# Column attention in tiles of eight positions, with one norm in place of two and the later weights issued during compute

## The chip, the cores and the metric

The kernel runs on one core of one Trainium2 chip. The metric is the device time of one launch in microseconds (us). The engines that matter here are TensorE (PE in the rows; its weight loads are shown apart as PEld), VectorE (DVE), ScalarE (ACT), GpSimd (POOL) and SyncE (SP), which issues the transfers of weights.

## The reference

The program is a tower of nine layers on h of 128 sequences x 128 positions x 64 features. The change is in the first two of them, and in when the weights of the others are fetched.

```python
h = W[x] + pe                                   # token embedding and positions
h = h + L0_attn(_layernorm(h), ...)             # the column attention
h = h + L0_ffn(_layernorm(h), ...)              # eight experts, and seven more layers behind

def L0_attn(m, gamma, beta, Wq, Wk, Wv, Wg, bg, Wo, bo):   # N = L = 128, D = 64, H = 8, C = 32
    mn = (m - mean(m)) * rsqrt(var(m) + EPS) * gamma + beta
    q, k, v = mn @ Wq, mn @ Wk, mn @ Wv         # each (N, L, H, C)
    g = sigmoid(mn @ Wg + bg)
    att = einsum('slhc,tlhc->sth', q, k) * scale          # sequences attend to sequences;
    att = softmax(att, axis=1)                            # the sum runs over all positions l
    o = einsum('sth,tlhc->slhc', att, v) * g
    return o @ Wo + bo
```

The input of the attention is a norm of a norm: `_layernorm(h)` first, and the attention's own norm behind it.

## The kernel before

Sequences lie on the 128 partitions. `column_scores` walks over the positions in 32 tiles of G = 4 (512 columns): GpSimd gathers the four rows of the embedding for each sequence (`gather`, L319), VectorE adds the table of positions twice (L260 into the residual `hs`, L261 into `embedded`) and forms the statistics of the first norm (`norm_stats`, L152 to L157), GpSimd raises the variance to -1/2 (`power`, L306), VectorE scales (L275), and the same is done again for the second norm. TensorE turns the result (L368), multiplies by Wq and Wk (L376), turns queries and keys head by head (L388), and adds the products over 4 positions x 32 channels to the scores of the eight heads (L397), which stay in `acc`. `column_softmax` runs once. `column_values` walks over the 32 tiles again: values and gates (L538), the attention's product (L545), the gate (L484), a turn (L555), the output projection (L564) and the residual (L498, L500).

Each engine has its own program; the order on each is written by hand. `in_order` takes a list of pieces with lags and runs its steps in a loop of two tiles; `sweep_wide` does the same for the wider tiles of the later layers (W = 8 positions, 16 tiles). Engines wait for one another by semaphores alone. An fp32 product is two instructions on TensorE, a transpose is one.

`build` sets the order of the stages. `load_weights` issues every transfer of its layers on SyncE's queue in one block; the next block begins when all engines have come to its end. The transfers are waited for later, by `await_loads`. In the kernel before, the weights of layers L0, C and L1 are issued ahead of the column attention and those of G, H, E and F between the column attention and the experts of layer L0 (`moe_layer`).

Of the kernel before, what the change touches and what calls it, by code (L numbers as in the profile page):

```python
# [17 lines left out]
P = 128  # L18
B = 128
# [148 lines left out]

def loads_A(nc, S, A, sb, load, zeroed):
    q = "L0_attn_"  # L170
    wqk = sb("A_wqk", [D, 2 * HD])
    load(wqk[:, 0:HD], A[q + "Wq"][:, :])
    load(wqk[:, HD:2 * HD], A[q + "Wk"][:, :])
    wvg = sb("A_wvg", [D + 1, 2 * HD])
    zeroed.append(wvg)
    load(wvg[0:D, 0:HD], A[q + "Wv"][:, :])
    load(wvg[0:D, HD:2 * HD], A[q + "Wg"][:, :])
    load(wvg[D:D + 1, HD:2 * HD], A[q + "bg"].rearrange("(a n) -> a n", a=1))
    load(sb("A_wo", [P, 2, D])[:], A[q + "Wo"].rearrange("(u p) d -> p u d", p=P))
    load(sb("A_bo", [P, D])[:, :], A[q + "bo"].rearrange("(a n) -> a n", a=1).to_broadcast([P, D]))  # L180
# [4 lines left out]
    load(sb("A_ids", [P, T], I32)[:, :], A["x"][:, :])  # L185


def column_attention(nc, S, A):


    h, ident = S["h"], S["ident"]
    SCALE = 1.0 / float(np.sqrt(CH)) / float(np.sqrt(T))
    with ExitStack() as ctx:
# [3 lines left out]
        sem = ctx.enter_context(semaphores(nc, "A"))  # L197

        hs = sb("hs", [P, T, D])
        mnT = sb("mnT", [D, T * B])  # L200
# [3 lines left out]
        acc = acc_ctx.enter_context(nc.psum_tensor("A_acc", [P, NH, P], F32))  # L204
        column_scores(nc, S, A, hs, mnT, acc)
        column_softmax(nc, S, acc, attT, SCALE)
        acc_ctx.close()
        column_values(nc, S, hs, mnT, attT)
# [3 lines left out]
def column_scores(nc, S, A, hs, mnT, acc):  # L212

    ident = S["ident"]
    with ExitStack() as ctx:
# [8 lines left out]
        xc = sb("xc", [P, G, D])  # L224
        sq = sb("sq", [P, G, D])
        total, var, rstd = sb("total", [P, G]), sb("var", [P, G]), sb("rstd", [P, G])
        xn = sb("xn", [P, 2, G, D])
        xT = sb("xT", [D, 2, COLS])
        table = S["h"]
        ids, rows = sb("ids", [P, 2, G], I32), sb("rows", [P, 2, G, D])  # L230
        embedded = sb("embedded", [P, G, D])
        gathered, table_in, summed = map(sem, ("gathered", "table_in", "summed"))
        qk = sb("qk", [P, 2, 2 * NH, G, CH])
        qkT = sb("qkT", [P, 2, 2 * NH, P])
        zero = sb("zero", [1, P])
        xT_ps = ps("xT_ps", [P, G // 2, P])
        tok_ps = ps("tok_ps", [P, 2, 2 * HD])
        turn_ps = ps("turn_ps", [P, 2, 4, P])
        stats_chain, var_ready, rstd_ready, xn_ready = sem("stats_chain"), sem("var_ready"), sem("rstd_ready"), sem("xn_ready")
        xT_ps_ready, xT_ready, kept = sem("xT_ps_ready"), sem("xT_ready"), sem("kept")  # L240
        tok_ps_ready, tok_a, tok_d = sem("tok_ps_ready"), sem("tok_a"), sem("tok_d")
        turn_ready, turned_a, turned_d = sem("turn_ready"), sem("turned_a"), sem("turned_d")
        scored, consts_set = sem("scored"), sem("consts_set")

        with nc.Block() as block:
            @block.sync
            def _(sp):
                sp.dma_start(table[:].rearrange("p t d -> p (t d)"),
                             A["positions"].rearrange("t d -> (t d)").rearrange("(a n) -> a n", a=1).to_broadcast([P, T * D])).then_inc(table_in, 16)
                sp.wait_ge(table_in, 16)  # L250

            @block.vector
            def _(dve):
# [3 lines left out]
                def embed(n, p):  # L257
                    dve.wait_ge(gathered, (n + 1) * G * 16)
                    here = table[:, bass.ds(n * G, G), :]
                    nc.vector.tensor_tensor(hs[:, bass.ds(n * G, G), :], rows[:, p, :, :], here, ALU.add)  # L260
                    nc.vector.tensor_tensor(embedded[:, :, :], rows[:, p, :, :], here, ALU.add).then_inc(summed, 1)  # L261
                    dve.wait_ge(summed, n + 1)

                def stats(m, n, p):

                    chain = Chain(dve, stats_chain, n * 2 + m, 4)
                    x = embedded[:, :, :] if m == 0 else xn[:, p, :, :]
                    norm_stats(dve, nc, chain, x, xc[:, :, :], sq[:, :, :], total[:, :], var[:, :]).then_inc(var_ready, 1)
                    chain.end()

                def scaled(m, n, p):
                    dve.wait_ge(rstd_ready, n * 2 + m + 1)
                    if m == 0:
                        wait_reuse(dve, xT_ps_ready, n - 1)
                    nc.vector.tensor_tensor(xn[:, p, :, :], xc[:, :, :], bc(rstd[:, :], D), ALU.mult).then_inc(xn_ready, 1)  # L275
                    dve.wait_ge(xn_ready, n * 2 + m + 1)

                def between(n, p):
                    scaled(0, n, p)
                    stats(1, n, p)  # L280

                def tokens(u):
                    def piece(n, p):
                        dve.wait_ge(tok_ps_ready, n * G + 2 * u + 2)
                        if u == 0:
# [2574 lines left out]
```

## Time and profile before

| | us |
|---|---|
| median of 3 runs | 5554.44 |
| lowest and highest | 5547.77, 5556.25 |
| the profiled execution's own time | 5556.88 |
| its span, first to last instruction | 5555.2 |
| TensorE busy | 4634.4 |
| VectorE busy | 3661.0 |
| ScalarE busy | 2924.1 |
| GpSimd busy | 2523.8 |

The mean granted clock of TensorE over the span was 0.881 of full speed. The profiled execution was 1.7 us longer than its span, and 2.4 us above the median of the runs. Busy times of engines overlap, so they do not add up to the span; what a stage costs is read from its place in time.

### The profile page before, as it was taken

Reading aid. Unit: us, or ns where it says so; the run is one execution under the profiler, and the core shown is the slowest. Engines: PE = TensorE matmul, PEld = TensorE weight load, DVE = VectorE, ACT = ScalarE, POOL = GpSimd, SP = SyncE. Lnnn points to the kernel's source line nnn. Section 1 sums busy time; section 2 is a strip of 40 time slices with the busy share of each in tenths; the row PEclk is TensorE's granted clock in tenths of the full one; section 3 lists DMA queues with packets and bytes.
Section 4 is the critical chain, followed back from the end, with each engine's and each line's share of the span. In section 5 each row is a group of like instructions: output and inputs, shape, how many; then the busy total and the mean of one; then the engine's idle time right before and its main releaser. Section 6 shows DMA issues by size and latency. Waiting matters only on the chain. (4 is left out here: it accounts for less than half of the span.)

```text
span 5555.2 us, 80577 instructions
## 1 busy us (share of the span) xinstructions
PE 4634.4 (83%) x24790; PEld 2294.3 (41%) x24790; DVE 3661.0 (66%) x5335; ACT 2924.1 (53%) x4729; POOL 2523.8 (45%) x2287
## 2 busy tenths in 40 slices
PE   5888958878888879989786898888888888888697
PEld 2456732224555522255554333333333333333232
DVE  4665536666676767655543688888888888887433
ACT  1222225546566634411132677777777777777254
POOL 3551000004555511100021688888888888888300
PEclk9888979998999999955566799999999999999799
DMA  1000010000000000000000233333333333333001
GB/s 57 10 11 2 0 27 0 0 4 2 2 2 2 2 1 0 0 0 0 0 0 0 100 130 129 129 137 129 129 129 130 129 129 135 131 129 140 13 0 30
DMA packets 77632, 292.21 MB, mean 53 GB/s; under 512 B 36178, under 2 KB 40350, under 8 KB 44574
## 3 DMA queue, kind: packets, MB, share of 16 engines
q1 hardware_dynamic: 73374, 285.78, 14.2%
q0 software_dynamic: 4096, 4.20, 0.4%
q8 instruction: 109, 1.79, 0.1%
q14 instruction: 53, 0.43, 0.0%
HBM read 283.66 MB, written 6.29 MB: 52 GB/s over the span
## 5 line engine op out<-in xcount | busy, mean ns | idle before, releaser
L2112 POOL TENSOR_TENSOR G_state<-G_state,G_c_wide 128x512 f32<-128x512 f32 x1024 | 1294.2, 1281 | 370.3 <-DVE G_state L2023 362.2
L2023 DVE TENSOR_TENSOR_SCAN G_state<-G_decay_ps,G_drive 128x512 f32<-128x512 f32 x1024 | 1200.1, 1206 | 139.9 <-ACT G_decay_ps L2201 139.6
L2352 PE MATMUL G_y_ps<-G_state,ident 128*128 128x512 f32 x2048 | 1090.0, 639 | 17.7 <-DVE G_mixed L2006 16.8
L2213 ACT COPY G_drive<-G_drive_ps 128x512 f32<-128x512 f32 x1024 | 597.4, 584 | 189.9 <-PE G_drive_ps L2342 107.6
L2352 PEld LDWEIGHTS G_y_ps<-G_state,ident 128*128 128x128 f32 x2048 | 343.9, 194 | 451.4 <-issue 324.1
L2342 PE MATMUL G_drive_ps<-G_diag,G_duT 32*128 32x256 f32 x4096 | 326.3, 437 | 173.6 <-ACT G_drive L2213 170.8
L2201 ACT ACTIVATE G_decay_ps<-G_dt,G_af 128x508 f32<-128x508 f32 x512 | 351.4, 686 | 87.5 <-DVE G_state L2023 85.0
L2201 ACT ACTIVATE G_decay_ps<-G_dt,G_ab 128x508 f32<-128x508 f32 x512 | 354.3, 692 | 71.9 <-DVE G_state L2023 71.9
L2342 PEld LDWEIGHTS G_drive_ps<-G_diag,G_duT 32*128 32x128 f32 x4096 | 202.6, 202 | 387.9 <-ACT G_drive L2213 369.8
L1174 POOL TENSOR_TENSOR C_e<-C_e 128x512 f32<-128x512 f32 x128 | 163.0, 1274 | 304.0 <-ACT C_e L1234 303.4
L817 DVE TENSOR_TENSOR L0m_hid<-L0m_hid,L0m_cw_ps 128x1024 f32<-128x1024 f32 x128 | 156.2, 1220 | 135.6 <-PE L0m_cw_ps L956 107.5
L1240 ACT COPY C_eT<-C_eT_ps 128x512 f32<-128x512 f32 x256 | 150.8, 589 | 168.9 <-PE C_eT_ps L1313 168.7
L1313 PE MATMUL C_eT_ps<-ident,C_e 128*128 128x128 f32 x1024 | 171.5, 291 | 71.9 <-ACT C_eT L1240 71.6
L850 POOL TENSOR_TENSOR L0m_rstd<-L0m_var,neg_half 128x8 f32<-128x8 f32 x16 | 26.2, 1636 | 437.6 <-DVE L0m_var L741 437.6
L897 ACT ACTIVATE L1m_hid<-L1m_hid_ps,L_ffn_b 128x1024 f32<-128x1024 f32 x128 | 142.6, 1114 | 156.4 <-PE L1m_hid_ps L934 156.2
L817 DVE TENSOR_TENSOR L1m_hid<-L1m_hid,L1m_cw_ps 128x1024 f32<-128x1024 f32 x128 | 156.2, 1220 | 100.0 <-PE L1m_cw_ps L956 92.5
L897 ACT ACTIVATE L0m_hid<-L0m_hid_ps,L_ffn_b 128x1024 f32<-128x1024 f32 x128 | 142.4, 1114 | 145.8 <-PE L0m_hid_ps L934 145.4
L2631 DVE TENSOR_TENSOR H_two<-H_two,H_w_pair 128x1024 f32<-128x1024 f32 x64 | 78.4, 1225 | 193.9 <-ACT H_two L2660 193.9
L1104 DVE TENSOR_REDUCE C_top<-C_s_ps 128x8 f32<-128x1024 f32 x128 | 156.2, 1221 | 74.2 <-PE C_s_ps L1302 74.2
L1542 POOL TENSOR_TENSOR E_rstd<-E_var,neg_half 128x4 f32<-128x4 f32 x32 | 32.2, 1006 | 358.3 <-DVE E_var L157 358.3
L376 PE MATMUL As_tok_ps<-A_wqk,As_xT 64*128 64x512 f32 x256 | 166.5, 782 | 10.1 <-ACT As_xT L334 9.3
L1313 PEld LDWEIGHTS C_eT_ps<-ident,C_e 128*128 128x128 f32 x1024 | 111.5, 144 | 144.8 <-ACT C_eT L1240 99.3
(439 smaller groups left out, 9394.1 us busy)
## 6 DMA issues: line engine op xcount, KB each, us to landing
G_c_wide<-G_c_rows SPq DMA_DIRECT2D x256, 1024.0 KB, 4.6
h<-in_positions_dram SPq DMA_DIRECT2D x1, 4096.0 KB, 13.0
out_dram<-h SPq DMA_DIRECT2D x1, 4096.0 KB, 20.7
As_rows<-in_L_tok_W_dram,As_ids POOLq DMA_INDIRECT x128
G_c_rows<-G_low SPq DMA_DIRECT2D x64, 32.0 KB, 4.5
L_ffn_w<-in_L_ffn_W_dram SPq DMA_DIRECT2D x6, 256.0 KB
C_alibi<-in_alibi_dram SPq DMA_DIRECT2D x1, 464.0 KB, 3.1
H_w<-in_L_ffn_W_dram SPq DMA_DIRECT2D x2, 128.0 KB
```

Of the source, the lines that this page charges most:

```text
L376: nc.tensor.matmul(tok_ps[:, g % 2, :], xT[:, p, g * P:(g + 1) * P], S["A_wqk"][:, :], start=True, stop=True).then_inc(tok_ps_ready, 1)
L817: nc.vector.tensor_tensor(hid[:, e % 4, :, :], hid[:, e % 4, :, :], cw_ps[:, :, :], ALU.mult).then_inc(gated, 1)
L897: nc.scalar.activation(hid[:, e % 4, :, :], hid_ps[:, e % 2, :, :], ACT.Gelu, bias=b1[:, e:e + 1]).then_inc(hid_ready, 1)
L1104: nc.vector.tensor_reduce(top[:, r, :, :], s_ps[:, :, r, :, :], X, ALU.max).then_inc(top_ready, 1)
L1174: nc.gpsimd.tensor_tensor(e64[:, :, :, :], e[:, q % 2, r, :, :, 0:64], e[:, q % 2, r, :, :, 64:128], ALU.add).then_inc(e64_ready, 1)
L1313: ins = nc.tensor.transpose(eT_ps[:, j, :], e[:, q % 2, r, j, u, :], ident[:, :])
L2023: nc.vector.tensor_tensor_scan(state[:, slot % RING, :], decay_ps[:, slot % 2, :, :].rearrange("p g t -> p (g t)"), drive[:, slot // HALF ...
L2112: nc.gpsimd.tensor_tensor(here, here, c_wide[:, slot // QUAD % 2, slot % QUAD, :], ALU.mult).then_inc(weighted, 1)
L2201: nc.scalar.activation(decay_ps[:, slot % 2, :, 1:], dt[:, k * (1 + p), :].rearrange("p (g t) -> p g t", g=G)[:, :, 1:], ACT.Exp, scale=S[ ...
L2213: nc.scalar.copy(dst, src).then_inc(drive_copied, 1)
L2342: ins = nc.tensor.matmul(drive_ps[:, b, (g % 2) * HALF * BLK:(g % 2 + 1) * HALF * BLK], duT[rows, k, g, :], diag[rows, k, g, side * HALF:( ...
L2352: nc.tensor.matmul(y_ps[:, :], ident[:, :], state[:, slot % RING, :], start=(s == 0), stop=(s == NST - 1)).then_inc(summed, 1)
```

## The change

All of it is in the column attention and in the loading. Names of the changed kernel are those of the lines with a +.

- Tiles have W = 8 positions (16 tiles, `sweep_wide`). Two positions' features fill the 128 partitions, so that weights are kept twice (`A_wq` and so on, rows 0 to 63 and 64 to 127).
- The two norms become one: variance times (1+EPS)/D plus EPS squared. The two adds of the table become one (`x`), ScalarE copies it to `hs`, and ScalarE squares.
- Queries and keys come out of the projection already turned (weights stationary), so that the turns of L388 go; a product of the scores then takes one position and one head, 32 rows, four of them at four row groups of the array.
- GpSimd takes the gathers' indices straight from `A_ids`, with no copy and no drain, in a program without a loop; its copy into `mnT` goes to ScalarE.
- In the values, gates come out turned, with their bias in ScalarE's activation; the attention's result is copied, turned and gated on the way out of PSUM; `bo` is added on GpSimd.
- `load_weights(hold=True)` issues nothing; `issue_loads` issues what is pending in the block of `column_scores` (behind the table of positions) and in that of the first `moe_layer`.

```diff
@@ column_scores, SyncE and GpSimd
                 sp.dma_start(table[:].rearrange("p t d -> p (t d)"),
                              A["positions"].rearrange("t d -> (t d)").rearrange("(a n) -> a n", a=1).to_broadcast([P, T * D])).then_inc(table_in, 16)
+                issue_loads(sp, S["pending"])
                 sp.wait_ge(table_in, 16)
...
+            def _(pool):
+                for n in range(WIDE + 1):
+                    if n < WIDE:
+                        if n >= 2:
+                            pool.wait_ge(embedded, n - 1)
+                        for g in range(W):
+                            nc.gpsimd.indirect_dma_start(
+                                out=rows[:, n % 2, g, :], out_offset=None, in_=A["L0_tok_W"][:, :],
+                                in_offset=bass.IndirectOffsetOnAxis(ap=S["A_ids"][:, n * W + g:n * W + g + 1].bitcast(U32), axis=0),
+                            ).then_inc((gathered_even, gathered_odd)[n % 2], 16)
+                    if n >= 1:
+                        pool.wait_ge(var_ready, n)
+                        nc.gpsimd.tensor_tensor(rstd[:, :], var[:, :], S["neg_half"][:, :], ALU.pow).then_inc(rstd_ready, 1)
@@ column_scores, VectorE
+                def embed(n, p):
+                    dve.wait_ge((gathered_even, gathered_odd)[p], (n + (2 - p)) * (W * 8))
+                    wait_reuse(dve, kept, n)
+                    nc.vector.tensor_tensor(x[:, :, :], rows[:, p, :, :], table[:, bass.ds(n * W, W), :], ALU.add).then_inc(embedded, 1)
...
+                def empty(k, n, p):
+                    dve.wait_ge(filled, 4 * n + k + 1)
+                    wait_reuse(dve, scored, (n - 1) * 4)
+                    nc.vector.tensor_copy((qT, kT)[k // 2][:, p, k % 2, 1, :, :], ring_ps[:, 1, :, :]).then_inc(emptied_d, 1)
+
+                def slot(_, n, p):
+                    if isinstance(n, int) and n == -1:
+                        embed(0, 0)
+                        variance(0)
+                        scaled(0)
+                    if inside(n):
+                        empty(0, n, p)
+                    if inside(n + 2):
+                        embed(n + 2, p)
+                    if inside(n):
+                        empty(1, n, p)
+                    if inside(n + 2):
+                        variance(n + 2)
+                    if inside(n):
+                        empty(2, n, p)
+                        empty(3, n, p)
+                    if inside(n + 2):
+                        scaled(n + 2)
@@ column_scores, ScalarE
+                def square(n):
+                    act.wait_ge(xc_ready, n + 1)
+                    wait_reuse(act, summed, n)
+                    nc.scalar.activation(sq[:, :, :], xc[:, :, :], ACT.Square).then_inc(sq_ready, 1)
+                    nc.scalar.copy(hs[:, bass.ds(n * W, W), :], x[:, :, :]).then_inc(kept, 1)
...
+                    if inside(n):
+                        empty(0, n, p)
+                    if inside(n + 2):
+                        square(n + 2)
+                    if inside(n):
+                        empty(1, n, p)
+                    if inside(n + 1):
+                        normed(n + 1, 1 - p)
+                    if inside(n):
+                        empty(2, n, p)
+                        empty(3, n, p)
@@ column_scores, TensorE
+                def project(k, n, p):
+                    if k == 0:
+                        pe.wait_ge(xT_ready, n + 1)
+                    wait_reuse(pe, emptied_a, 4 * n + k)
+                    wait_reuse(pe, emptied_d, 4 * n + k)
...
+                def scores(q, n, p):
...
+                    for r in range(2):
+                        for u in range(2):
+                            for j in range(4):
+                                head = slice(j * CH, (j + 1) * CH)
+                                ins = nc.tensor.matmul(acc[:, j, u, :], qT[head, p, u, r, q, :], kT[head, p, u, r, q, :],
+                                                       start=False, stop=True, skip_group_check=True)
@@ column_values, ScalarE
+                def copy_o(u, n):
+                    act.wait_ge(o_ready, 2 * n + u + 1)
+                    wait_reuse(act, turned, 4 * n - 2 + 2 * u)
+                    nc.scalar.copy(o[:, u, :, :, :].rearrange("p g j c -> p j g c"), o_ps[:, :, :, :]).then_inc(o_copied, 1)
@@ column_values, TensorE
+                def gates(u, n, p):
+                    if u == 0:
+                        pe.wait_ge(v_a, 2 * n + 2)
+                        pe.wait_ge(v_d, 2 * n + 2)
+                    else:
+                        pe.wait_ge(g_done, 2 * n + 1)
@@ moe_layer
+            @block.sync
+            def _(sp):
+                issue_loads(sp, S["pending"])
@@ load_weights
-    def load(dst, src):
-        loads.append((dst, src))
+    def load(dst, src, later=False):
+        (held if hold or later else loads).append((dst, src))
...
+def issue_loads(sp, pending):
+    for dst, src, held_loaded in pending:
+        sp.dma_start(dst, src).then_inc(held_loaded, 16)
@@ build
-        first = load_weights(nc, S, A, ["first", "A"])
-        early = load_weights(nc, S, A, ["L0", "C", "L1"])
+        first, values_loaded = load_weights(nc, S, A, ["first", "A"])
+        _, early = load_weights(nc, S, A, ["L0", "C", "L1"], hold=True)
         await_loads(nc, first)
-        column_attention(nc, S, A)
-        later = load_weights(nc, S, A, ["G", "H"])
+        column_attention(nc, S, A, values_loaded)
+        S["pending"] = []
+        _, later = load_weights(nc, S, A, ["G", "H"], hold=True)
```

GpSimd's program in the scores, before, is this in the loop, for one tile of four positions (`As_ids` is the copy of the indices, `As_rows` the gathered rows):

```order
L306 TENSOR_TENSOR As_rstd<-As_var,neg_half 128x4
L316 ISA
L316 COPY As_ids<-A_ids 128x4
L319 DMA As_rows<-in_L_tok_W_dram,As_ids 128x64 x4
L311 ISA
L311 COPY A_mnT<-As_xT 64x512
L305 REGISTER_ALU
L306 TENSOR_TENSOR As_rstd<-As_var,neg_half 128x4
```

In the changed kernel it begins like this, and goes on with eight gathers and a power for each tile of eight positions:

```order
L250 DMA As_rows<-in_L_tok_W_dram,A_ids 128x64 x16
L256 ISA
L256 TENSOR_TENSOR As_rstd<-As_var,neg_half 128x8
L250 DMA As_rows<-in_L_tok_W_dram,A_ids 128x64 x8
L256 TENSOR_TENSOR As_rstd<-As_var,neg_half 128x8
```

One power stands where four stood for the same eight positions, and the power of a tile now stands behind the gathers of the next tile.

TensorE's program in the scores, before, is this for one tile of four positions (`As_tok_ps` queries and keys, `As_turn_ps` their turns, `A_acc` the scores; an x counts products, not instructions):

```order
L368 MATMUL As_xT_ps<-ident,As_xn 128x128 x2
L388 MATMUL As_turn_ps<-ident,As_qk 128x128 x8
L376 MATMUL As_tok_ps<-A_wqk,As_xT 128x512 x2
L388 MATMUL As_turn_ps<-ident,As_qk 128x128 x8
L376 MATMUL As_tok_ps<-A_wqk,As_xT 128x512 x2
L397 MATMUL A_acc<-As_qkT 128x128 x8
```

And in the changed kernel for one tile of eight positions (`As_ring_ps` holds one projection at a time):

```order
L370 MATMUL As_ring_ps<-As_xT,A_wq 128x512 x2
L381 MATMUL A_acc<-As_kT,As_qT 128x128 x16
L370 MATMUL As_ring_ps<-As_xT,A_wq 128x512 x2
L381 MATMUL A_acc<-As_kT,As_qT 128x128 x16
L359 MATMUL As_xT_ps<-ident,As_xn 128x128 x4
L370 MATMUL As_ring_ps<-As_xT,A_wk 128x512 x2
L381 MATMUL A_acc<-As_kT,As_qT 128x128 x16
L370 MATMUL As_ring_ps<-As_xT,A_wk 128x512 x2
L381 MATMUL A_acc<-As_kT,As_qT 128x128 x16
```

For eight positions 32 turns are gone, and 64 products of the scores with 32 rows each stand where 16 with 128 rows stood.

SyncE's queue, before, around the start of the column attention (`h` holds the table of positions there; weights of L0, L1 and C stand at the dots, 38 transfers in all):

```order
L2765 DMA A_beta<-in_L_attn_beta_dram 64x1 x2
L2765 DMA A_ids<-in_x_dram 128x128
L2765 DMA L_ffn_w<-in_L_ffn_W_dram 64x8x128
...
L2765 DMA C_wo<-in_L_attn_Wo_dram 128x2x64
L2765 DMA C_bo<-in_L_attn_bo_dram 128x64
L248 DMA h<-in_positions_dram 128x8192
```

And in the changed kernel:

```order
L2829 DMA ident<-in_ident_dram 128x128
L2829 DMA A_ids<-in_x_dram 128x128
L2829 DMA A_wq<-in_L_attn_Wq_dram 64x256 x2
L2829 DMA A_wk<-in_L_attn_Wk_dram 64x256 x2
L2829 DMA A_gamma<-in_L_attn_gamma_dram 64x1 x2
L2829 DMA A_beta<-in_L_attn_beta_dram 64x1 x2
...
L238 DMA h<-in_positions_dram 128x8192
L2837 DMA part_experts<-in_part_experts_dram 128x8
L2837 DMA rev<-in_rev_dram 128x8
L2837 DMA A_wv<-in_L_attn_Wv_dram 64x256 x2
```

Ten transfers stand ahead of the table where 15 and then 38 stood, and the weights of the values and of the layers L0, C and L1 behind it.

## Rows read from the trace of the kernel before

**Rows 1.** Stages: window, length, busy PE, PEld, DVE, ACT, POOL (instructions), clock, DMA, GB/s.
```profile
45.63:458.71 413.08, 331.85 (x1344) 201.30 (x1344) 249.92 (x576) 110.77 (x192) 211.56 (x251) 0.85 0.05 10
471.80:736.28 264.48, 260.29 (x1536) 191.84 (x1536) 144.04 (x288) 67.80 (x160) 18.71 (x31) 0.97 0.00 0
749.31:793.22 43.91, 0.00 (x0) 0.00 (x0) 0.49 (x2) 0.00 (x0) 0.00 (x0) 0.54 0.36 83
793.22:1250.00 456.78, 370.23 (x1653) 120.44 (x1654) 293.10 (x633) 223.55 (x242) 27.81 (x17) 0.91 0.01 2
```

**Rows 2.** Timeline of POOL in the scores: start, duration, what, idle before.
```profile
263.94 1.11 POOL L319 DMA_INDIRECT As_rows<-in_L_tok_W_dram,As_ids  x1 [1.15 <-issue]
265.36 0.94 POOL L319 DMA_INDIRECT As_rows<-in_L_tok_W_dram,As_ids  x1 [0.30 <-issue]
...
268.81 0.61 POOL L311 COPY A_mnT<-As_xT 64x512 f32 x1
```

**Rows 3.** Timeline of DVE and of PE at the same place.
```profile
270.48 0.43 DVE L275 TENSOR_TENSOR As_xn<-As_xc,As_rstd 128x256 f32<-128x256 f32 x1 [4.00 <-POOL As_rstd L306]
...
270.96 0.44 PE L368 MATMUL As_xT_ps<-ident,As_xn 128*128 128x128 f32 x2 [2.91 <-DVE As_xn L275]
```

**Rows 4.** A stretch of three us behind that wait, columns as in group 1.
```profile
274.00:277.00 3.00, 3.00 (x6) 1.00 (x5) 1.12 (x2) 0.58 (x1) 1.83 (x3) 0.50 0.00 0
```

**Rows 5.** Timeline of the start: SyncE's issues (SPq) and the first add.
```profile
10.88 0.65 SPq L2765 DMA_DIRECT2D L_ffn_w<-in_L_ffn_W_dram  x1
...
30.96 0.47 SPq L2765 DMA_DIRECT2D C_bo<-in_L_attn_bo_dram  x1
32.21 0.33 SPq L248 DMA_DIRECT2D h<-in_positions_dram  x1
...
45.63 0.42 DVE L260 TENSOR_TENSOR A_hs<-As_rows,h 128x256 f32<-128x256 f32 x1 [13.16 <-DMA As_rows<-in_L_tok_W_dram,As_ids]
```

**Rows 6.** Timeline of SyncE's issues between the attention and the experts, first and last.
```profile
751.12 0.33 SPq L2765 DMA_DIRECT2D G_eye<-in_block_eye_dram  x1
...
791.97 0.29 SPq L2765 DMA_DIRECT2D F_route<-in_L_ffn_route_id_dram  x1
```

**Rows 7.** Timeline of PE in the values, one tile of four positions.
```profile
491.45 1.88 PE L538 MATMUL Av_vg_ps<-A_wvg,Av_xs 65*128 65x512 f32 x4
493.17 1.04 PE L555 MATMUL Av_turn_ps<-ident,Av_og 128*128 128x128 f32 x8
...
495.76 1.90 PE L564 MATMUL Av_y_ps<-A_wo,Av_ogT 128*128 128x64 f32 x16
497.49 2.00 PE L545 MATMUL Av_o_ps<-Av_v,A_attT 128*128 128x128 f32 x16
499.33 0.59 PE L538 MATMUL Av_vg_ps<-A_wvg,Av_xs 65*128 65x512 f32 x1
```

**Rows 8.** Timeline of PE in the later layer C, whose products are at row groups.
```profile
1509.64 1.12 PE L1302 MATMUL C_s_ps<-C_kT,C_qT 32*128 32x128 f32 x32
1510.69 0.66 PE L1313 MATMUL C_eT_ps<-ident,C_e 128*128 128x128 f32 x4
1511.27 1.13 PE L1367 MATMUL C_ring_ps<-C_wv,C_xT 64*128 64x256 f32 x8
1512.34 0.66 PE L1313 MATMUL C_eT_ps<-ident,C_e 128*128 128x128 f32 x4
```

**Rows 9.** Groups by line, shapes apart: count, busy, mean ns, idle before.
```profile
L850 POOL TENSOR_TENSOR L0m_rstd<-L0m_var,neg_half 128x8 f32<-128x8 f32 x16 | 26.2, 1636 | 437.6 <-DVE L0m_var L741 437.6
L287 DVE COPY As_qk<-As_tok_ps 128x512 f32<-128x512 f32 x64 | 44.0, 687 | 63.2 <-PE As_tok_ps L376 62.9
L343 ACT COPY As_qk<-As_tok_ps 128x512 f32<-128x512 f32 x64 | 37.4, 585 | 77.0 <-PE As_tok_ps L376 77.0
L897 ACT ACTIVATE L0m_hid<-L0m_hid_ps,L_ffn_b 128x1024 f32<-128x1024 f32 x128 | 142.4, 1114 | 145.8 <-PE L0m_hid_ps L934 145.4
```

**Rows 10.** Waits of PE in layer C: total, times, longest.
```profile
PE C_s_ps L1292 <- issue: 8.9, 5, 2.0
```

More of the change, by code:

```diff
@@ new lines, in slot @@
+                def slot(_, n, p):
+                    if isinstance(n, int) and n == -1:
+                        turn(0)
+                    for k in range(4):
+                        if k == 2 and inside(n + 1) and not (isinstance(n, int) and n == -1):
+                            turn(n + 1)
+                        if inside(n):
+                            project(k, n, p)
+                        if inside(n - 1):
+                            scores(k, n - 1, 1 - p)
+                sweep_wide(pe, slot, 1)
@@ new lines, in output, with slot @@
+                def output(n):
+                    dve.wait_ge(y_ready, n + 1)
+                    x = hs[:, bass.ds(n * W, W), :]
+                    nc.vector.tensor_tensor(x, x, y_ps[:, :, :], ALU.add).then_inc(y_used, 1)
+                def slot(_, n, p):
+                    if inside(n + 1):
+                        empty(0, n + 1, 1 - p)
+                    if inside(n - 1):
+                        output(n - 1)
+                    if inside(n + 1):
+                        empty(1, n + 1, 1 - p)
+                    if inside(n):
+                        gate(0, n, p)
+                        gate(1, n, p)
@@ new lines, in add_bo, with slot @@
+                def add_bo(n):
+                    pool.wait_ge(y_used, n + 1)
+                    x = hs[:, bass.ds(n * W, W), :]
+                    nc.gpsimd.tensor_tensor(x, x, mid(S["A_bo"][:, :], W), ALU.add).then_inc(bo_done, 1)
+                def slot(_, n, p):
+                    if isinstance(n, int) and n == -1:
+                        fetch(0, 0)
+                    if inside(n + 2):
+                        fetch(n + 2, p)
+                    if inside(n - 1):
+                        add_bo(n - 1)
@@ L516, in _ @@
+                sweep_wide(pool, slot, 1)
             @block.scalar
             def _(act):
[L518 to L528 removed]
@@ new lines, in gates @@
+                def gates(u, n, p):
+                    if u == 0:
+                        pe.wait_ge(v_a, 2 * n + 2)
+                        pe.wait_ge(v_d, 2 * n + 2)
+                    else:
+                        pe.wait_ge(g_done, 2 * n + 1)
+                    for r in range(2):
+                        half = slice(r * D, (r + 1) * D)
+                        ins = nc.tensor.matmul(ring_ps[:, r, :], S["A_wg"][half, u * P:(u + 1) * P], xs[half, p, :, :], start=True, stop=True)
+                    ins.then_inc(g_filled, 1)
@@ new lines, in turn, with output @@
+                def turn(u, n):
+                    pe.wait_ge(o_copied, 2 * n + u + 1)
+                    for half in range(2):
+                        wait_reuse(pe, gated, 4 * n + 2 * u + half - 1)
+                        for g in range(half * 4, half * 4 + 4):
+                            ins = nc.tensor.transpose(oT_ps[:, g, :], o[:, u, g, :, :].rearrange("p j c -> p (j c)"), ident[:, :])
+                        ins.then_inc(turned, 1)
+                def output(n):
+                    pe.wait_ge(gated, 4 * n + 4)
```

424 lines of the change are left out of this document (180 added, 244 removed).

## The prediction

> **What bounds the kernel now.** I read the stages first, then the timeline of each engine inside a stage, then the groups by line for prices. The change touches four stretches, and each has another limit. Up to the first add at 45.63 nothing computes: SyncE issues 38 transfers of later layers, 0.54 us each (10.88 to 31.43), before it comes to the table of positions, and the first add follows the table's issue by 13.4 us [rows 5]. The scores take 413.1 us, with TensorE busy for 332 of them at a mean clock of 0.85 [rows 1]. No engine is full there. VectorE waits 4.00 us for GpSimd's power, and TensorE waits 2.91 us behind it [rows 3]: it is a chain over three engines, run through twice for two norms. The values take 264.5 us, 260 of them with TensorE busy at clock 0.97 [rows 1]: that stage is TensorE's own. Then 43.9 us follow with every engine idle [rows 1], while SyncE issues from 751.12 to 792.26 [rows 6]. Only the last two numbers could be read from the shares of busy time; the first two are waits.
>
> **The start.** Ahead of the table go 5 of the 15 transfers of the first block and all 38 of the second, so 43 x 0.54 = 23.2 us [rows 5]. What was covered before is the landing of the last of the ten that stay. No row shows a small transfer alone; they are 0.39 MB, and the table, 4.2 MB, took 13.4 us, so 0 to 1.3 us in proportion. I take 1.3, since a transfer also has a start. Gain 21.9. The first gathers start with the table, as before. The displaced issues run behind the table while GpSimd gathers; they need some 28 us of the stage's 200, and the values need theirs only at its end.
>
> **The scores.** I price one tile of eight positions on each engine.
> - GpSimd: four gathers took 263.94 to 268.81, 4.87 us; four more at 0.94 + 0.30 make 9.84 [rows 2]. One power of eight columns is 1.64 [rows 9]. From the power to the next gather I take 0.35: at least the 0.30 between gathers, at most the 1.15 that stood behind copy and drain [rows 2]. Together 11.85. Copy, drain, one of two powers and the copy into `mnT` are gone.
> - TensorE, at full clock: 32 instructions of 32 rows took 1.05 us (1509.64 to 1510.69), and a projection in two row halves 1.07 for the same number of columns (1511.27 to 1512.34); four turns took 0.58 [rows 8]. One tile is 0.58 + 4 x 1.07 + 4 x 1.05 = 9.06.
> - VectorE: nine operations of 512 elements at 0.69 and one small, 6.4. ScalarE: eight at some 0.6, 4.8 [rows 9].
>
> These overlap, but `ring_ps` holds one projection, so each waits for both copies out of the one before. I walked one tile: projection 0 ends at 1.07 and is emptied by 1.8; VectorE's embed takes 1.85 to 4.0; ScalarE squares and copies until 5.3 and empties projection 1 until 5.9; projection 2 starts then, 1.1 us later than TensorE could. The tile takes 10.15. That is below GpSimd's 11.85, so **GpSimd's gathers set the pace**, and TensorE is idle for 2.8 us in a tile, in gaps below 1.7.
>
> The sum from the table's issue: two tiles of gathers 9.84 + 0.3 + 9.84, the first power 1.7, fourteen periods of 11.85 (165.9), then what is left when the gathers end: scale 0.7, tile 13 9.1, tile 14 9.3, tile 15 8.4, the last products 4.2. That is 219.3, or 205.9 from the first add. I add 3 for a cold start and for instructions that come late at the loop's end; layer C's much longer loop lost 8.9 us in five times [rows 10], and 0 to 10 are the ends. Gain 413.1 - 208.9 = 204.2.
>
> On the changes of row groups inside a tile: four turns take 0.58 where eight in one mode took 0.87 (7.88 less the other pieces), so 0.14 us goes at each change [rows 7, 8]. The page "TensorEngine Tiling (Array Packing)" of the Trainium skill, Key Properties, says that changing the mode drains TensorE, which speaks against small packed products between full ones. The trace agrees, at 0.14 us; the prices above hold it already, and without it the eight changes in a tile of the values would cost 8 x 0.14 x 16 = 18 us less, and the scores nothing less, since GpSimd paces them.
>
> **Softmax.** The last copy is halved over two engines (-0.5), one more block is waited in (+0.9), a memset of 0.9 goes. I take 0, within 1 either way.
>
> **The values.** A tile of four takes 491.45 to 499.33, 7.88 us: two projections of 1.72, output 1.73, attention 1.84, turns 0.87 [rows 7]; eight positions take 15.76. After: the attention's 16 instructions have 256 columns, half of 0.43, so 3.44; values and gates in row halves 4 x 1.07 = 4.28; turns 1.74; output 3.46; four entries into row halves 0.56. Sum 13.5. One wait is added: the second half of the gates goes into `ring_ps` only when ScalarE has done both sigmoids of the first, 1.2 us, against 1.0 of turns in front of it. I take 0.25, so 13.75. Behind that waiting product on TensorE stand the next attention and all the tile's output. ScalarE: two copies of 1024 at 1.11 and six of 512, 5.8; VectorE 4.9 [rows 9]; neither is near the 13.75. Sixteen tiles are 220; fill and drain were 264.5 - 32 x 7.88 = 12.3, and 14 with longer tiles. Gain 30.5.
>
> **The idle stretch.** 41.1 us of issues move into the experts of layer L0 [rows 6], which last 457 us with DMA busy for 0.01 [rows 1] and have no work on SyncE. Their weights are needed three layers later. If that cover were gone the 41 would come back. What stays is 2.8 us for the blocks' ends, and 0.4 for memsets. Gain 40.7.
>
> **Sum.** 21.9 + 204.2 + 30.5 + 40.7 = 297.3. The profiled span of 5555.2 becomes 5257.9, with 1.7 around it 5259.6; the runs' median lies 2.4 below the profiled execution, so 5257.
>
> **The rivals.**
> 1. *Hand-overs set the pace.* For it: the walk leaves only 1.7 us, and the embed waits for gathers that must land within 3 us of their issue (the power, a scale and one copy lie between). If a tile takes 13 to 15 us, 14 x 1.2 to 14 x 3.2 come on top: 5274 to 5302. Against it: VectorE's long wait there names the power, not a gather [rows 3].
> 2. *TensorE falls to the lower clock.* For it: behind the 2.91 us wait the clock was 0.50, the lower of the two levels (1.2 of 2.4 GHz) [rows 3, 4]. At that level a tile takes 18.1 + 0.8 = 18.9, longer than GpSimd's. In all tiles: 7.05 x 14 + 18 = 117, so 5374; in half of them 5316. Against it: my gaps stay below 1.7, and TensorE would then be busy all the time. The page "TensorE: Matmul & The Clock Gate" of the Trainium skill, The HAM clock gate, says that "the default state is throttled, and activity releases the throttle"; the trace agrees by that 0.50 behind an idle TensorE.
> 3. *The row groups do not run side by side.* Then scores cost 128 x 0.115 = 14.7 and projections 6.9, a tile 22.2: 10.35 x 14 + 36 = 181, and 43 in the values, so 5481. Against it: 1.05 us for 32 instructions is 0.033 each, where full ones took 0.115 [rows 7, 8].
> 4. *The gathers get dearer* (the other side). Indices come from a column of `A_ids`, 128 words apart, in place of four packed ones. All 128 gathers are on the path, so the gain is gone when each costs 297 / 128 = 2.3 us more, 3.6 in place of 1.24; at 4.0 the time is 5610. Against it: nothing in GpSimd's rows depends on the packing that I can see, and nothing but the offsets changes.
> 5. *The gathers get cheaper*: without the 0.30 between them GpSimd's period is 9.7, the walk's 10.15 decides, and 1.7 x 14 go: 5233.
>
> **How the numbers follow.** Forecast, 5240 to 5274: 0.61. Rival 1: 0.17. Rival 2: 0.13, a third of it below 5310. Rival 3: 0.03. Rival 4: 0.02. Rival 5: 0.04. The range from 5238 to 5310 takes in the forecast, rival 1 and the low third of rival 2, together 0.82. It leaves out 5233 and the long tails. A measurement of this kernel tells 0.2% (11 us) from no change. Only rival 4, beyond its point, is slower: 0.02; within 0.2% I leave 0.01; faster 0.97.
>
> **What the changed profile would show.** Right: the first add near 24 us; GpSimd's rows in the scores without a wait but for its own issue, powers 11.85 us apart; the last score product near 233; 13.7 us from one attention to the next in the values; some 3 us from the last copy of the turned `h` to the experts' first memset, and the issues of G, H, E and F under the experts. Wrong: a wait of GpSimd for the variance in each tile (rival 1), clocks of 0.5 to 0.8 in the scores (rival 2), 0.115 us between products of 32 rows (rival 3), gathers of another duration (rivals 4 and 5). I would be wrong by much only if the stage of the scores is paced by something that I did not price.

## The result, and the profile after

The changed kernel takes 5248.84 us (median of 4 runs, 5245.54 to 5254.68), the kernel before beside it 5551.48: a ratio of 0.9456, 95% interval 0.9439 to 0.9472. The forecast was 5257, in a range of 5238 to 5310. The profiled execution took 5250.48, of which the span is 5248.7.

The stages of the changed kernel, with the columns of [rows 1]: the scores, the softmax, the values, the turn of `h` and the stretch without work.

```profile
26.10:234.20 208.10, 164.05 (x2368) 96.73 (x2368) 98.42 (x160) 75.04 (x128) 144.35 (x131) 0.96 0.15 27
234.20:246.20 12.00, 1.98 (x10) 1.57 (x8) 5.79 (x6) 1.64 (x2) 0.66 (x2) 0.69 0.00 1
246.20:483.40 237.20, 225.42 (x1408) 164.72 (x1408) 73.11 (x112) 92.63 (x129) 29.29 (x31) 0.97 0.00 0
483.40:495.54 12.14, 10.60 (x64) 10.44 (x64) 5.53 (x8) 4.68 (x8) 0.00 (x0) 0.86 0.01 1
495.54:498.24 2.70, 0.00 (x0) 0.00 (x0) 0.49 (x2) 0.00 (x0) 0.00 (x0) 0.98 0.00 0
```

Against [rows 1], stage by stage, predicted and found:

| | before | after | gain | forecast |
|---|---|---|---|---|
| up to the first add | 45.63 | 26.10 | 19.5 | 21.9 |
| scores | 413.1 | 208.1 | 205.0 | 204.2 |
| softmax | 13.1 | 12.0 | 1.1 | 0 |
| values | 264.5 | 237.2 | 27.3 | 30.5 |
| turn of `h` | 13.0 | 12.1 | 0.9 | 0 |
| idle stretch | 43.9 | 2.7 | 41.2 | 40.7 |
| sum | | | 295.0 | 297.3 |

The two spans differ by 306.5, the medians by 302.6, for the profiled execution before lay 5.4 above its median and the one after 1.6. Of the difference of the spans, 11.5 us came from code that the change does not touch; the last section finds them.

The timeline of the start answers to [rows 5].

```profile
9.04 0.33 SPq L238 DMA_DIRECT2D h<-in_positions_dram  x1
...
9.87 1.20 POOL L250 DMA_INDIRECT As_rows<-in_L_tok_W_dram,A_ids  x1 [9.38 <-issue]
...
18.86 0.94 POOL L250 DMA_INDIRECT As_rows<-in_L_tok_W_dram,A_ids  x1 [0.30 <-issue]
...
26.10 0.69 DVE L266 TENSOR_TENSOR As_x<-As_rows,h 128x512 f32<-128x512 f32 x1 [16.68 <-DMA As_rows<-in_L_tok_W_dram,A_ids]
```

The first add comes 17.1 us behind the table's issue, not 13.4. The table is not what came late. Its transfer, before and then after (size, us from issue to landing):

```profile
h<-in_positions_dram SPq DMA_DIRECT2D x1, 4096.0 KB, 13.0
h<-in_positions_dram SPq DMA_DIRECT2D x1, 4096.0 KB, 13.3
```

It had landed more than 3 us before the add; what was left to wait for were the gathered rows. A tile of eight needs eight gathers, the eighth ends at 19.80, and the add comes only 6.3 us later. With the later weights ahead of the table (run 1) it is 3.2 us, and the add follows the table's issue by 14.0; with four gathers a tile and the weights behind the table (run 12) the add follows by 13.9. So it took both, the eight gathers and the weights beside them. The sum lost nothing by it, for GpSimd issued the gathers of two tiles until 30 us in any case.

GpSimd in the scores, one period, beside [rows 2].

```profile
103.60 1.68 POOL L256 TENSOR_TENSOR As_rstd<-As_var,neg_half 128x8 f32<-128x8 f32 x1
105.46 1.44 POOL L250 DMA_INDIRECT As_rows<-in_L_tok_W_dram,A_ids  x1 [0.18 <-issue]
...
115.78 1.68 POOL L256 TENSOR_TENSOR As_rstd<-As_var,neg_half 128x8 f32<-128x8 f32 x1
```

From power to power it is 12.18 us, against 11.85 in the forecast; no row waits for another engine. All of GpSimd's waits in the scores, before and then after (total, times, longest), say the same:

```profile
POOL As_rstd L306 <- DVE As_var L157: 130.4, 33, 10.2
POOL As_rows L319 <- issue: 63.6, 124, 1.1
```

```profile
POOL As_rows L250 <- issue: 33.6, 116, 0.3
POOL As_rstd L256 <- DVE As_var L278: 5.0, 1, 5.0
```

### The profile page after: what moved, and what is told of

It is laid out like the page before. It is cut to its first block and busy times, and to the rows that moved or that the text cites. A ratio compares the mean times of both kernels' runs of the same rounds, so it can differ in the third digit from the quotient of the medians.

```text
span 5248.7 us, 80506 instructions
## 1 busy us (share of the span) xinstructions
PE 4400.7 (84%) x25690; PEld 2135.2 (41%) x25690; DVE 3438.8 (66%) x4741; ACT 2909.3 (55%) x4634; POOL 2475.9 (47%) x2175
## 3 DMA queue, kind: packets, MB, share of 16 engines
q8 instruction: 115, 1.88, 0.2%
## 5 line engine op out<-in xcount | busy, mean ns | idle before, releaser
L2415 PE MATMUL G_y_ps<-G_state,ident 128*128 128x512 f32 x2048 | 1102.3, 645 | 17.7 <-DVE G_mixed L2069 17.2
L913 POOL TENSOR_TENSOR L0m_rstd<-L0m_var,neg_half 128x8 f32<-128x8 f32 x16 | 26.2, 1636 | 371.4 <-DVE L0m_var L804 371.4
L1171 DVE TENSOR_TENSOR C_e<-C_s_ps,C_top 128x1024 f32<-128x1024 f32 x128 | 156.8, 1225 | 21.7 <-DVE C_top L1167 19.2
```

Source lines behind the costliest of these rows:

```text
L1171: nc.vector.tensor_tensor(e[:, q % 2, r, :, :, :], s_ps[:, :, r, :, :], bc(top[:, r, :, :], T), ALU.subtract).then_inc(shifted, 1)
L2415: nc.tensor.matmul(y_ps[:, :], ident[:, :], state[:, slot % RING, :], start=(s == 0), stop=(s == NST - 1)).then_inc(summed, 1)
```

## Experiments

Times are medians beside the kernel before on the same chip; "stage" is read from each run's trace.

**1 and 2. The loading undone, in two halves.** Before `await_loads(nc, first)` (run 1), or before `await_loads(nc, early)` (run 2):

```
+        with nc.Block() as block:
+            @block.sync
+            def _(sp):
+                issue_loads(sp, S["pending"])
+        S["pending"] = []
```

> The changed kernel, with the later weights issued ahead of the table of positions again, in a block of their own. 48 issues of 0.54 us go ahead, 26 us. Theory (the stretch up to the last score product is paced by GpSimd from its first gather on): everything shifts by 26 to 28 us, first gather near 37, last score product near 261, time near 5276. Rival A (the landing of the table decides): the first add goes from 26.1 to 9.04 + 27 + 13.4 = 49.5, so 23.4 us. Rival B (the issues were hidden before as well): no change, 5249.

> The changed kernel, with the weights of G, H, E and F issued in a block of their own between attention and experts again. Theory (SyncE's issues stand alone there, 42 us): every engine idles for some 41 us more before the experts' first memset, time near 5290. Rival (the experts wait for something else there, or pay under the new cover what they save here): 5249 to 5265.

Run 1: 5274.64, 25.8 us more. GpSimd's first gather, the first add and the last score product, by tile:

```profile
L250 POOL DMA_INDIRECT As_rows<-in_L_tok_W_dram,A_ids x128: 940/950/1445, 36.1 to 225.6; - x128
L266 DVE TENSOR_TENSOR As_x<-As_rows,h x16: 680/681/693, 49.2 to 229.4; 128x512 f32<-128x512 f32 x16
...
L381 PE MATMUL A_acc<-As_kT,As_qT x2048: 268/270/577, 82.9 to 258.9; 32*128 32x128 f32 x187
```

The first gather moved by 26.2, the first add by 23.1 and the last product by 25.0 (it was at 233.9). That lies between the theory and rival A and does not part them; rival B is out. Run 2: 5287.34, 38.5 more; the experts' first memset goes from 498.24 to 538.4, 40.2 us. The 42 us under the experts cost nothing there: from that memset to layer C's first product of `kT` and `qT` it is 477.6 us with them and 474.0 without, but also 474.2 with them in run 4.

**3. The values of before.** `column_values` of the kernel before on the new scores, with its own weights, and in its fetch:

```
+                    for r in range(2):
+                        ins = nc.gpsimd.tensor_copy(xs[0:D, p, :].rearrange("d (q r t) -> d q r t", r=2, t=P)[:, :, r, :],
+                                                    mnT[r * D:(r + 1) * D, bass.ds(n * 2, 2), :])
```

> The changed kernel with the values of the kernel before: tiles of four, one 65-row projection with the bias as a row, gates before the turn; fetched from the new layout in two copies. Theory (that stage is TensorE's own in both forms, 7.88 us a tile of four against 14.12 of eight): the stage goes from 237 to 264 us, time near 5276; the prediction's term was 30.5, so 5279. Rival (the stage's gain is not TensorE's, or GpSimd's two copies of each tile stand on the path): more than 15 us away from that.

5288.93, 40.1 more. The stage, columns as above:

```profile
246.00:511.70 265.70, 260.25 (x1536) 191.84 (x1536) 144.30 (x289) 68.59 (x161) 25.30 (x64) 0.97 0.00 0
```

The stage is 28.5 us longer, and the experts start at 527.6, 29.4 later: the theory's size. The other 11 us are again in untouched code (last section).

**4, 5 and 12. What paces the scores.** Run 4 takes the power from GpSimd; run 5 gives it a second one; run 12 is run 4 with half the gathers, so it leaves out part of the lookup.

```
-                        nc.gpsimd.tensor_tensor(rstd[:, :], var[:, :], S["neg_half"][:, :], ALU.pow).then_inc(rstd_ready, 1)
...
+                    nc.vector.reciprocal(rstd[:, :], root[:, :]).then_inc(rstd_ready, 1)
...
+                    nc.scalar.activation(root[:, :], var[:, :], ACT.Sqrt).then_inc(root_ready, 1)
```

```
+                        nc.gpsimd.tensor_tensor(spare[:, n - 1, :], two[:, :], S["neg_half"][:, :], ALU.pow)
```

```
-                        for g in range(W):
+                        for g in range(W // 2):
```

> The changed kernel with the power taken off GpSimd: a square root on ScalarE and a reciprocal on VectorE. Theory (GpSimd's gathers and power set the pace of the scores, 12.2 us a tile): GpSimd keeps 8 gathers at 1.25, a tile falls to 10.2 to 10.6, where TensorE and its hand-overs are next, so 1.6 to 2.0 x 15 = 24 to 30 us less, 5219 to 5225. Rival 1 (the hand-overs between TensorE, ScalarE and VectorE set the pace): the chain is as long as before or longer, a tile stays at 12 or more, 5245 to 5260. Rival 2 (TensorE at the lower clock in part of each tile is what lasts): a tile near 11.5, 5238.

> The changed kernel with a second power of 128x8 on GpSimd in each tile, of constants into a spare tile that nobody reads. Theory (GpSimd sets the pace of the scores): a tile grows by one power, 1.65 us, from 12.2 to 13.85, and the time by 16 x 1.65 = 26, to 5275. Rival (hand-overs or TensorE set the pace and GpSimd has room): 5249 to 5255.

> The kernel with the root on ScalarE, and only four of the eight gathers in each tile: the other four positions use the rows of the first four, so that part of the lookup is left out. It shows what is behind GpSimd. Theory (the prediction's walk: hand-overs around the one ring leave TensorE's tile at 10.15, as long as eight gathers): a tile stays at 9.5 to 10.1, 0 to 10 us less than with all gathers, 5215 to 5225. Rival (TensorE's own 9.06 is reached): a tile at 9.1, 14 us less, 5211.

Run 4: 5224.67 (ratio to before 0.9415, 0.9395 to 0.9435), last score product 28.2 us earlier: the theory's 24 to 30. GpSimd has only gathers left. TensorE's waits in 100 us of the scores, after and then run 4:

```profile
PE As_ring_ps L370 <- DVE As_qT L288: 12.6, 8, 2.0
PE As_ring_ps L370 <- ACT As_qT L329: 4.0, 5, 0.9
```

```profile
PE As_ring_ps L378 <- ACT As_qT L333: 7.5, 10, 1.0
```

The 2 us once a tile were VectorE standing at the power with `qT` behind it; they went with it. Run 5: 5264.29, last score product 16.5 later. Right in direction, but 1.2 us a tile instead of 1.65: GpSimd got 0.4 back, as its first gather shows:

```profile
111.95 1.64 POOL L259 TENSOR_TENSOR As_spare<-As_two,neg_half 128x8 f32<-128x8 f32 x1
112.00 0.69 DVE L287 TENSOR_TENSOR As_xn<-As_xc,As_rstd 128x512 f32<-128x512 f32 x1 [2.63 <-POOL As_rstd L258]
...
113.76 1.03 POOL L252 DMA_INDIRECT As_rows<-in_L_tok_W_dram,A_ids  x1 [0.18 <-issue]
```

That gather took 1.44 where VectorE's scale ran beside it, and 1.03 here, where the scale ran beside the spare power. Run 12: 5218.51, a tile still takes 10.0 us, and now GpSimd waits:

```profile
POOL As_rows L251 <- DVE As_x L264: 54.7, 10, 6.5
```

So the walk through the hand-overs (10.15 in the prediction) and eight gathers (10.0) end together: run 4 has reached both. Run 4 alone also takes a hand-over between GpSimd and VectorE away; run 5, whose spare power nobody waits for, shows that it is GpSimd's own time that counts.

**6. The order of the score products.**

```
-                    for r in range(2):
-                        for u in range(2):
-                            for j in range(4):
+                    for j in range(4):
+                        for r in range(2):
+                            for u in range(2):
```

> The changed kernel with the score products in another order: the four products of one row group stand behind one another, where neighbours had lain in different row groups. Theory (products of 32 rows cost a quarter only where the neighbour lies in another row group): most of the 128 products of a tile go from 0.033 us towards 0.115, TensorE's tile grows by 7.9 to 10.5 us to 18 to 20.5 and takes over from GpSimd, so 95 to 135 us more, 5345 to 5385. Rival (the order does not matter): 5249; then the gain of TensorE lies in the number of rows alone.

5361.93, 113 more. TensorE is busy for 288.9 of the 290 us from 60 to 350, at clock 1.00:

```profile
167.74 2.82 PE L381 MATMUL A_acc<-As_kT,As_qT 32*128 32x128 f32 x32
170.48 1.13 PE L370 MATMUL As_ring_ps<-As_xT,A_wq 64*128 64x512 f32 x4
```

From 167.74 to 170.48 for 32 instructions (16 products), 0.086 each, against 0.034 in the changed kernel:

```profile
111.42 1.17 PE L381 MATMUL A_acc<-As_kT,As_qT 32*128 32x128 f32 x32
112.52 1.13 PE L370 MATMUL As_ring_ps<-As_xT,A_wk 64*128 64x512 f32 x4
```

The page "TensorEngine Tiling (Array Packing)" of the Trainium skill, Key Properties, says that different tiles of the array can run matmuls in parallel; here they did so with neighbours in the queue in different row groups, and much less with neighbours in one. In the new order neighbours also go to the same accumulator, `acc[:, j]`; this run does not part the two.

**7, 10, 11 and 9. One norm, or the gathers' place?** Run 7 is the kernel before with one norm. It fell short, and so the next three were made. Run 10 is the kernel before with both norms and the gathers ahead of the powers, run 11 has both edits, and run 9 is the changed kernel with the powers first again.

```
+        return nc.vector.tensor_scalar(var, total, (1.0 + EPS) / D, EPS * EPS, ALU.mult, ALU.add)
...
-                               (2, tokens(1)), (1, lambda n, p: scaled(1, n, p))], TILES)
+                               (2, tokens(1))], TILES)
...
-                in_order(pool, [(1, power(0)), (0, gather), (2, keep), (1, power(1))], TILES)
+                in_order(pool, [(1, power(0)), (0, gather), (2, keep)], TILES)
```

```
-                    wait_reuse(pool, summed, n)
+                    wait_reuse(pool, summed, n - 1)
...
-                        ).then_inc(gathered, 16)
+                        ).then_inc((gathered_even, gathered_odd)[p], 16)
...
-                in_order(pool, [(1, power(0)), (0, gather), (2, keep), (1, power(1))], TILES)
+                in_order(pool, [(0, gather), (1, power(0)), (2, keep), (1, power(1))], TILES)
```

```
                 for n in range(WIDE + 1):
+                    if n >= 1:
+                        pool.wait_ge(var_ready, n)
+                        nc.gpsimd.tensor_tensor(rstd[:, :], var[:, :], S["neg_half"][:, :], ALU.pow).then_inc(rstd_ready, 1)
                     if n < WIDE:
...
-                    if n >= 1:
...
```

> The kernel before, with its two norms in one and nothing else of the change. Theory (its scores are a chain run through twice, with GpSimd waiting 3.6 to 3.9 us of each tile of four for the variance): one power and one run of the chain go, GpSimd's own work of 8.3 us a tile is left as the limit, so 12.9 falls to 8.3 to 10, that is 93 to 147 us of the 205, and the time to 5405 to 5460. Rival (the gain of the scores is TensorE's, from the packed products and the tiles of eight): less than 40 us, so above 5512.

> The kernel before with both norms and tiles of four, but with GpSimd's gathers ahead of the powers: two semaphores for the gathered rows, so that a tile's gathers need only the embed of two tiles back. Theory (serial loop over gathers, landing, embed, first norm, second norm): the landing and the embed leave the loop, GpSimd's own work is 9.4 and it waits some 2 us between its two powers, so a tile of four falls from 12.9 to 11.0 to 11.8, 35 to 60 us less, 5492 to 5517. Rival (the two norms are the loop): within 15 us of 5552.

> The kernel before with one norm and the gathers ahead of the power, still in tiles of four with full products. Theory (the two edits together cut the loop; GpSimd's own 8.3 us a tile of four is what is left): from 11.5 to 8.3 to 9.0, 80 to 100 us below the run with one norm alone, 5405 to 5425; so these two carry about 130 of the 205, and tiles of eight with packed products the rest. Rival (TensorE, ScalarE and VectorE hand over as slowly as before, and only tiles of eight with packed products help): 5480 or more.

> The changed kernel with GpSimd's order turned round as in the kernel before: in each tile the power of the tile before comes first and the gathers behind it. Theory formed after the run with one norm (the gathers that run a whole tile ahead are the larger part of the gain; with the power ahead of them the loop is serial over GpSimd, a landing and VectorE): a tile is power 1.67, gathers 10.5, landing 1.5, embed to variance 4.0 to 5.4, so 18 to 19.4 in place of 12.2, and 87 to 108 us more, 5336 to 5357. Rival (one norm, the tile of eight and the packing carry the gain, and the order of two independent pieces on GpSimd does not matter): below 5270.

| | median | last score product (first gather at 33.3 or 33.4) | tile of four, power to power |
|---|---|---|---|
| before | 5551.48 | 458.4 | 12.6 |
| 7, one norm | 5504.86 | 425.6 | 11.6 |
| 10, gathers ahead | 5517.31 | 419.2 | 11.2 |
| 11, both | 5423.15 | 335.2 | 8.4 |

Run 7 missed: 33 us in the stage, not 93 to 147. That is its rival's size, though run 11, with no packed products, gave far more; the median fell by 50, of which layer F (last section) gave 16. In run 7 GpSimd waits for the variance as long as before (130.4), in runs 10 and 9 it still waits. Run 7, run 10, run 9, and then run 11:

```profile
POOL As_rstd L304 <- DVE As_var L158: 129.3, 32, 10.0
```

```profile
POOL As_rstd L306 <- DVE As_var L157: 84.4, 33, 4.4
```

```profile
POOL As_rstd L248 <- DVE As_var L278: 90.7, 16, 9.5
```

```profile
POOL As_rstd L304 <- DVE As_var L158: 21.2, 16, 6.7
```

What GpSimd waits for was visible in run 7 on VectorE: the rows that it had itself just asked for.

```profile
204.67 0.94 POOL L317 DMA_INDIRECT As_rows<-in_L_tok_W_dram,As_ids  x1 [0.31 <-issue]
...
207.09 0.43 DVE L262 TENSOR_TENSOR A_hs<-As_rows,h 128x256 f32 x1 [4.61 <-DMA As_rows<-in_L_tok_W_dram,As_ids]
...
209.96 1.05 POOL L304 TENSOR_TENSOR As_rstd<-As_var,neg_half 128x4 f32<-128x4 f32 x1 [3.73 <-DVE As_var L158]
```

Four gathers, a landing, embed and statistics, power, then the next gathers: a loop in series. In the kernel before, with two norms, the gathers stood between the two powers:

```profile
279.32 0.17 DVE L157 TENSOR_SCALAR As_var<-As_total 128x4 f32<-128x4 f32 x1
280.17 0.94 POOL L319 DMA_INDIRECT As_rows<-in_L_tok_W_dram,As_ids  x1 [0.30 <-issue]
...
281.70 1.04 POOL L306 TENSOR_TENSOR As_rstd<-As_var,neg_half 128x4 f32<-128x4 f32 x1
```

The second variance is done at 279.49, but GpSimd comes to its power only at 281.70. With both norms and the gathers ahead (run 10) the second power's own wait takes its place, 2.4 us in most tiles; only the two together open the loop, 123 us of the 205. The theory of run 11 had GpSimd as the next limit, but there it still waits some 0.7 us in a tile of 8.4, and TensorE is busy nearly throughout. From 100 to 200 us, columns as in [rows 1]:

```profile
100.00:200.00 100.00, 94.82 (x502) 60.60 (x501) 66.43 (x144) 41.09 (x72) 66.99 (x84) 1.00 0.07 16
```

That is 16 us of TensorE for eight positions, at the full clock; in run 4 it is 9.3 (92.5 of 100 us, in tiles of 10.0). So most of the other 82 us could not have come without the change of TensorE's products; how they divide between the turns that go, the packed products and the wider tile was not tested. Run 9 closes the loop again in the new form: 5326.35, 77.5 more, the powers 17.2 us apart in the mean. The forecast of 87 to 108 was high because eight gathers took 9.9, not 10.5, and embed to variance 3.8, not up to 5.4.

**8. A start without the weights.** Run 4, with `wq`, `wk`, gamma and beta issued behind the table:

```
+                for dst, src in S["soon"]:
+                    sp.dma_start(dst, src).then_inc(soon_in, 16)
                 issue_loads(sp, S["pending"])
```

> The kernel with the root on ScalarE, and GpSimd's gathers started earlier: only the identity and the indices are waited for ahead of the table; the weights of q and k, gamma and beta are issued behind it and waited for by ScalarE and TensorE. Theory (the path begins at GpSimd's first gather, and its gathers pace the scores): the first gather goes from 9.9 to some 5 us, and all behind it by 4.9, so 5225 becomes 5220. Rival (the table or the weights decide the start): no change, 5225, or a few us more.

The first gather is at 4.8 and the last score product at 200.4, 5.3 earlier than in run 4; the median, 5222.50 (0.9403, 0.9385 to 0.9420), cannot be told from run 4's. Both beat the changed kernel.

## Why the prediction was right, step by step

- **GpSimd's gathers set the pace: shown** by runs 4, 5 and 12. The period was mis-sized by 0.33: the gather behind the power takes 1.44 where 1.11 was put, and the power 1.68 where 1.64 was. The last gather ended at 200.9, 3 us later than by the sum; what follows took 33.4, for which 31.7 and a reserve of 3 had been put.
- **What bound the scores before** was told in half. The prediction named a chain run through twice for two norms. Runs 7, 10 and 11 show that the gathers stood in that chain too, since `wait_reuse(pool, summed, n)` and the place of the power let no gather run ahead. The sum was right because it priced the new order, in which GpSimd waits for nothing, not because it had the old loop right.
- **Hand-overs (rival 1)**: not the pace here; they are at 10.0 us, 2.2 below it, and equal to eight gathers (runs 4 and 12). TensorE's gap was up to 2.0 us, though, where the prediction put all of them below 1.7.
- **The lower clock (rival 2)**: in part. The mean clock was 0.96 in the scores. Until 61 us TensorE's groups took some 2.08. Later, in five tiles, a group of projections or score products behind a wait of 2 us took up to 2.09 in place of 1.13 or 1.17, and soon after 1.13 again; behind other such waits nothing changed. GpSimd's pace covered it.
- **Row groups (rival 3)**: they run side by side; in the order of run 6 they cost 113 us more.
- **The price of a gather (rivals 4 and 5)**: 1.25 from one to the next, as in [rows 2].
- **The start: 19.5 for 21.9.** The table's issue moved by 23.2, a little more than put. But the term took the 13.4 us behind it for the table's and left out that a tile of eight waits for eight gathers, whose rows land late beside the displaced transfers (6.3 us behind the last one's end). It did not matter, since GpSimd, not the table, begins the path: start and scores together gave 224.5 for 226.1.
- **The values: 27.3 for 30.5.** One tile of eight, TensorE:

```profile
283.14 1.99 PE L588 MATMUL Av_o_ps<-Av_v,A_attT 128*128 128x256 f32 x8
285.07 1.13 PE L566 MATMUL Av_ring_ps<-A_wv,Av_xs 64*128 64x256 f32 x8
286.13 3.79 PE L605 MATMUL Av_y_ps<-A_wo,Av_ogT 128*128 128x64 f32 x32
289.75 1.95 PE L588 MATMUL Av_o_ps<-Av_v,A_attT 128*128 128x256 f32 x8
291.63 1.13 PE L566 MATMUL Av_ring_ps<-A_wv,Av_xs 64*128 64x256 f32 x8
292.69 1.09 PE L597 MATMUL Av_oT_ps<-ident,Av_o 128*128 128x128 f32 x8
293.71 1.13 PE L578 MATMUL Av_ring_ps<-Av_xs,A_wg 64*128 64x512 f32 x4
294.77 1.09 PE L597 MATMUL Av_oT_ps<-ident,Av_o 128*128 128x128 f32 x8
296.21 1.13 PE L578 MATMUL Av_ring_ps<-Av_xs,A_wg 64*128 64x512 f32 x4 [0.34 <-ACT Av_gT L531]
```

The next one starts at 297.27: 14.13 for 13.75. Nearly all of it is the attention, 1.93 and 1.88 in place of two times 1.72; the added wait of 0.34 was put at 0.25. Sixteen times 0.38 is 6.1; fill and drain gave 2.9 of it back, 11.1 in place of 14.
- **The idle stretch: 41.2 for 40.7**, and run 2 gives it back. The issues stand under the experts at 498.16 to 539.8.
- Softmax and turn of `h` gave 2.0 us that the sum held at 0.
- **The total owes something to chance.** The six stages gave 295.0 for 297.3, with errors of -2.4, +0.8, -3.2, +0.5 and +2.0. Layer F, which no term held, gave 32.8 more, and layer G and the other layers took 21 of it back. Had only F moved, the time would have fallen below the range.

## What to carry to other kernels

When an engine issues its own transfers, look at what stands in front of the issue in its queue: a gather behind an operation that waits for the last gather's data makes a loop in series, which no wait row names as such. Cutting one link of such a loop may give little (33 and 39 us here) and two of them far more than the sum (123), and the engine behind it may then be the limit at once (TensorE in run 11). Count the new order by the engine that will have no waits left, and take the next one's walk as the floor for what comes after.

## What the runs showed of the hardware

- **Untouched code moved.** In layer F the same 584 instructions of TensorE ran at another clock. Before, and then after, columns as in [rows 1]:

```profile
2773.80:3009.30 235.50, 189.12 (x585) 134.91 (x584) 92.83 (x236) 86.59 (x211) 54.61 (x90) 0.64 0.00 0
```

```profile
2485.00:2687.70 202.70, 148.28 (x584) 106.56 (x584) 92.34 (x234) 85.82 (x210) 54.63 (x90) 0.82 0.00 0
```

Over all profiles F took 220 to 235 us in the kernel before and its three variants, 203 to 213 in the changed one and its variants; clock and time go together, and nothing here shows why the clock settles where it does. F alone gave 32.8 us.
- **Layer G gave 14.3 back.** From its first product to its end it took 2075.4 us before and 2089.7 after. After, but not before, ScalarE waits at one line for nothing that the profile shows:

```profile
ACT G_decay_ps L2264 <- issue: 27.8, 13, 2.3
```

Run 3, whose G was longest, has no such row on ScalarE but one on VectorE:

```profile
DVE G_total L1959 <- issue: 55.7, 13, 4.7
```

Both come 13 times in G's loop. The row on ScalarE stands in all other runs of the changed kernel too (26.1 to 27.4 in 13 times), and in none of the variants of the kernel before. The page "Runtime: NRT & Kernel Launch" of the Trainium skill, Instruction fetch mechanics, says that a taken branch whose target is outside the window of loaded instructions has to fetch it first. Programs of another length ahead of G could shift that window; the rows do not speak against it, and no run here tested it. The account of the 11.5 closes with some 7 us lost in the other layers, up to 3 in each, about what two runs of one kernel differ by.
- **The first gather behind the power took 1.44 us, the others in the steady part 0.94 to 1.04.** VectorE's scale runs beside it and reads `xc` and `rstd`. The page "GPSIMD Engine Reference" of the Trainium skill, Specifications, says that GpSimd shares its interfaces to SBUF with VectorE, with contention where VectorE reads two inputs from there. Run 5, where the scale runs beside the spare power and that gather takes 1.03, would fit. Run 4 does not: there the add of the table, with two operands from SBUF, lies wholly inside a gather that takes 0.94.

```profile
102.68 0.94 POOL L251 DMA_INDIRECT As_rows<-in_L_tok_W_dram,A_ids  x1 [0.30 <-issue]
102.87 0.68 DVE L264 TENSOR_TENSOR As_x<-As_rows,h 128x512 f32<-128x512 f32 x1
```

So the cause of the 1.44 stays open.
